# Adding the bias to the residual rows on GpSimd, two running sums on VectorE, and a new division of the mask seeds in a graph attention layer

## What was changed

`BY_SCALAR` goes from 17 tiles to 15, `BY_VECTOR` from 3 to 2, `VECTOR_ADDS` from one sum to two. GpSimd adds `bo` to the loaded residual rows in each step (before, it did so only after the last); VectorE then adds one tensor to the projection in place of two in a row. `x_res` is loaded again after `y` is made rather than after the first of the two additions. `TABLE` places the items anew. A branch for masks on GpSimd, which served no tile, is dropped.

```diff
 TABLE = [
...
+    (0, ("cols", 1, 1)), (0, ("fill", "q", 0)), (0, ("add", 1)), (2, ("fill", "k", 1)), (2, ("values", 6)),
+    (2, ("cols", 1, 0)), (3, ("max", 1, 1, 0)), (3, ("fill", "k", 3)), (5, ("max", 1, 1, 1)), (5, ("mask", 1, 2)),
+    (5, ("fill", "q", 3)), (6, ("fill", "k", 2)), (7, ("fill", "q", 1)), (7, ("max", 1, 1, 2)), (8, ("denoms",)),
+    (8, ("fill", "k", 0)), (10, ("turn", "denoms")), (10, ("max", 1, 1, 3)), (11, ("max", 1, 2, 0)), (11, ("bias",)),
+    (11, ("values", 7)), (11, ("drain",)), (12, ("recip",)), (12, ("max", 1, 2, 1)), (14, ("mask", 1, 3)),
+    (14, ("max", 1, 2, 2)), (14, ("values", 0)), (15, ("fill", "q", 2)), (15, ("max", 1, 2, 3)),
+    (17, ("max", 1, 3, 0)), (17, ("values", 1)), (17, ("max", 1, 3, 1)), (18, ("cols", 1, 3)), (19, ("max", 1, 3, 2)),
+    (20, ("add", 2)), (21, ("max", 1, 3, 3)), (21, ("divide",)), (21, ("shift",)), (23, ("q",)), (23, ("values", 2)),
+    (23, ("cols", 1, 2)), (23, ("add", 3)), (23, ("copy", "q")), (23, ("shift_row",)), (24, ("norm", 2)),
+    (24, ("low", "q")), (24, ("mask", 2, 0)), (24, ("add", 5)), (24, ("v",)), (25, ("k",)), (25, ("copy", "k")),
+    (25, ("add", 6)), (25, ("add", 7)), (25, ("low", "k")), (26, ("project",)), (27, ("copy", "v")),
+    (27, ("mask", 2, 1)), (27, ("values", 3)), (27, ("values", 4)), (28, ("max", 2, 0, 0)), (29, ("max", 2, 0, 1)),
+    (29, ("values", 5)), (29, ("stats",)), (29, ("max", 2, 0, 2)), (31, ("max", 2, 0, 3)), (31, ("pow",)),
 ]
-BY_VECTOR = (4, 7, 28)
-VECTOR_ADDS = (3,)
-BY_SCALAR = (5, 6, 8, 9, 10, 11, 12, 13, 17, 22, 23, 24, 25, 27, 29, 30, 31)
-EARLY = (5, 6, 8, 11, 13, 17, 24, 31)
+BY_VECTOR = (5, 9)
+VECTOR_ADDS = (3, 5)
+BY_SCALAR = (4, 10, 11, 12, 13, 16, 17, 18, 19, 24, 25, 26, 28, 30, 31)
+EARLY = (10, 11, 13, 17, 19, 24, 26, 31)
...
                 if item == ("scores", 2) and s == 0 or item[0] == "pow" and s < STEPS:
-                    sp.wait_ge(res_added, s)
+                    sp.wait_ge(y_ready, NB * s)
                     sp.dma_start(x_res[:], x_steps[s]).then_inc(res_loaded, 16)
...
+                if item == ("bias",):
+                    pool.wait_ge(res_loaded, 16 * s)
+                    pool.wait_ge(weights_loaded, 48)
+                    nc.gpsimd.tensor_tensor(x_res[:], x_res[:], bo_sb[:].unsqueeze(1).broadcast_to([P, NB, E]), ALU.add
+                                            ).then_inc(res_biased, 1)
...
                 if kind == "project":
-                    dve.wait_ge(weights_loaded, 48)
                     dve.wait_ge(norm_ready, NB * (s - 1))
...
-                        dve.wait_ge(res_loaded, 16 * s)
-                        nc.vector.tensor_tensor(projected, projected, x_res[:], ALU.add).then_inc(res_added, 1)
-                        dve.wait_ge(res_added, s)
-                        nc.vector.tensor_tensor(y[:], projected, bo_sb[:].unsqueeze(1).broadcast_to([P, NB, E]), ALU.add
-                                                ).then_inc(y_ready, NB)
+                        dve.wait_ge(res_biased, s)
+                        nc.vector.tensor_tensor(y[:], projected, x_res[:], ALU.add).then_inc(y_ready, NB)
```

More of the change, by code:

```diff
@@ L21 @@
 TABLE = [
[L22 to L31, removed]
@@ L32 @@
-    (23, ("add", 6)), (23, ("low", "k")), (23, ("add", 7)), (23, ("copy", "v")), (24, ("project",)),
-    (25, ("mask", 2, 1)), (26, ("values", 3)), (26, ("max", 2, 0, 0)), (27, ("max", 2, 0, 1)), (27, ("stats",)),
-    (28, ("values", 4)), (28, ("values", 5)), (29, ("max", 2, 0, 2)), (31, ("max", 2, 0, 3)), (31, ("pow",)),
-]
-BY_VECTOR = (4, 7, 28)
-VECTOR_ADDS = (3,)
-BY_SCALAR = (5, 6, 8, 9, 10, 11, 12, 13, 17, 22, 23, 24, 25, 27, 29, 30, 31)
-EARLY = (5, 6, 8, 11, 13, 17, 24, 31)
-GPSIMD_MASKS = ()
+    (0, ("cols", 1, 1)), (0, ("fill", "q", 0)), (0, ("add", 1)), (2, ("fill", "k", 1)), (2, ("values", 6)),
@@ L88, in build_kernel @@
              (6, ("k",)), (6, ("copy", "k")), (6, ("low", "k")), *((8 + h, ("fill", which, h)) for h in range(H) for which in "qk")]
-    AFTER = ([("denoms",), ("turn", "denoms"), ("values", LAST, MT - 1), ("recip",), ("drain",), ("norm", 2)]
+    AFTER = ([("bias",), ("denoms",), ("turn", "denoms"), ("values", LAST, MT - 1), ("recip",), ("drain",), ("norm", 2)]
              + [("divide", c) for c in range(NB)] + [("project",), ("stats",), ("pow",), ("norm", 1)])
@@ L258, in build_kernel @@
         recips_ready = sem("recips_ready")
-        res_added = sem("res_added")
         concat_ready = sem("concat_ready")
@@ L282, in stacks_full @@
             eng.wait_ge(stacks_loaded[h], 16 * (STACK_DMAS * b + STACK_DMAS // 2))
-        def by_gpsimd(s, item):
-            return item[2] in GPSIMD_MASKS and s >= 0
         def mask_free(eng, to, c):
@@ L405, in part @@
                     add_group(pool, nc.gpsimd, s, item[1])
[L406 to L411, removed]
                 if item[0] == "norm" and s - item[1] < LAST:
@@ L433, in part @@
                     nc.gpsimd.tensor_tensor(offset[:], minus_mean[:], rstd[:], ALU.mult).then_inc(offset_ready, 1)
[L434 to L439, removed]
             run(part)
@@ L588, in part @@
                         nc.scalar.copy((q_hi if what == "q" else k_hi)[:], job[slot][:]).then_inc(hi_ready, 1)
-                if kind == "mask" and not by_gpsimd(s, item):
+                if kind == "mask":
                     to, c = s + item[1], item[2]
@@ L694, in part @@
                                 dve.wait_ge(job_full[slot], uses(n) + 1)
-                            dve.wait_ge(res_biased, 1)
+                            dve.wait_ge(res_biased, STEPS)
                             half = job[slot][:, c // 2 * HALF:c // 2 * HALF + 2 * E].rearrange("p (c e) -> p c e", c=2)
```

## The program it belongs to

```python
Q, K, V = (einsum('bnd,hde->bhne', x, W) for W in (Wq, Wk, Wv))
scores  = einsum('bhne,bhme->bhnm', Q, K) / sqrt(32)
attn    = softmax(where(adj > 0, scores, -inf), axis=-1)
concat  = einsum('bhnm,bhme->bhne', attn, V)  # heads side by side
y       = x + concat @ Wo.T + bo
out     = (y - mean(y)) / sqrt(var(y) + 1e-5)   # over the 128 features
```

## Where the time went without the edit

| | before |
|---|---|
| median of 3 runs | 582.08 us (581.16 to 584.35) |
| profiled execution's own time | 581.25 us |
| its span | 579.4 us |
| PE busy | 539.9 us (93%) |
| PEld busy | 267.9 us (46%) |
| ACT busy | 506.8 us (87%) |
| DVE busy | 466.4 us (81%) |
| POOL busy | 431.4 us (74%) |
| chain that ended last, by engine | PE 81%, issue 7%, POOL 4% |

### One profiled run, no edit

The page is one execution under the profiler, slowest core; times in us unless marked ns, Lnnn a source line. Parts: engine busy times, 40 slices in busy tenths (PEclk is TensorE's granted clock), DMA queues, the critical chain, the costliest instruction groups (busy, mean ns, idle before and its releaser), DMA issues.

```text
span 579.4 us, 9615 instructions
## 1 busy us (share of the span) xinstructions
PE 539.9 (93%) x2824; PEld 267.9 (46%) x2824; DVE 466.4 (81%) x830; ACT 506.8 (87%) x907; POOL 431.4 (74%) x219
## 2 busy tenths in 40 slices
PE   5486799999999999999999999999999999899883
PEld 2233354545454454545544454545454554444331
DVE  1485577998889888989889888988999888888384
ACT  3033699999999999999999999999999999999991
POOL 5400457698896979697997979697988979798924
PEclk9656799999999999999999999999999999999998
DMA  3995686359955997369945997289744995331011
GB/s 138 213 248 132 162 203 164 94 140 231 205 137 112 212 230 187 86 160 257 186 128 115 229 223 182 58 186 259 164 145 115 231 207 137 110 75 39 2 36 37
DMA packets 111491, 89.45 MB, mean 154 GB/s; under 512 B 75984, under 2 KB 93008, under 8 KB 111440
## 3 DMA queue, kind: packets, MB, share of 16 engines
q1 hardware_dynamic: 110576, 87.13, 63.0%
q0 software_dynamic: 576, 1.57, 1.2%
q10 hardware_dynamic: 288, 0.13, 0.1%
HBM read 42.40 MB, written 4.46 MB: 81 GB/s over the span
## 4 chain that ended last, share of the span: by engine, by line
PE 81%; issue 7%; POOL 4%; SPq 3%; ACT 2%; DMA 2%; DVE 1%; ACTq 0%; POOLq 0%; DVEq 0%
PE job L494 22%; PE scores L469 20%; PE heads_acc L479 19%; PE scores L468 7%; PE job L500 5%; PE job L523 4%; SPq L314 2%; PE job L507 2%; PE job L535 2%; POOL prob_sums L328 2%; ACT probs L558 1%; DMA adj_in<-adj 1%; DMA wk_sb<-wk 1%; POOL concat L423 1%; POOL rstd L430 1%
## 5 line engine op out<-in xcount | busy, mean ns | idle before, releaser
L635 DVE CUSTOM_DVE_ANT_0 masked_scores<-job,mask 128x1024 bf16<-128x1024 f32 x256 | 302.7, 1219 | 24.1 <-PE job L494 21.2
L558 ACT ACTIVATE probs<-scores 128x512 f32<-128x512 f32 x512 | 281.8, 601 | 21.7 <-PE scores L469 17.9
L469 PE MATMUL scores<-q_stack,k_stack 97*128 97x512 f32 x512 | 228.0, 497 | 6.5 <-ACT scores L567 4.5
L328 POOL TENSOR_TENSOR prob_sums<-probs 128x2048 f32<-128x2048 f32 x30 | 138.1, 4602 | 104.2 <-ACT probs L558 101.4
L328 POOL TENSOR_TENSOR prob_sums<-prob_sums,probs 128x2048 f32<-128x2048 f32 x45 | 206.8, 4596 | 11.3 <-ACT probs L558 6.3
L494 PE MATMUL job<-k_stack,q_stack 96*128 96x512 f32 x512 | 178.7, 433 | 12.5 <-DMA k_stack<-k_lo 6.5
L567 ACT ACTIVATE scores<-mask_cols 128x512 f32<-128x512 bf16 x272 | 160.8, 616 | 3.3
L494 PEld LDWEIGHTS job<-k_stack,q_stack 96*128 96x128 f32 x512 | 95.2, 200 | 86.4 <-DVE row_max L635 37.4
L479 PE MATMUL heads_acc<-probs,values 128*32 128x512 f32 x1024 | 130.3, 604 | 0.0
L469 PEld LDWEIGHTS scores<-q_stack,k_stack 97*128 97x128 f32 x512 | 99.1, 194 | 66.2 <-ACT probs L558 32.1
L593 ACT ACTIVATE mask<-adj_in,masked 128x1024 bf16<-128x1024 int32 x64 | 73.5, 1150 | 22.8 <-DMA adj_in<-adj 16.6
(11 more groups left out here) (48 smaller groups left out, 282.1 us busy)
## 6 DMA issues: line engine op xcount, KB each, us to landing
adj_in<-adj SPq DMA_DIRECT2D x64, 512.0 KB, 4.3
q_stack<-q_hi SPq DMA_DIRECT2D x64, 128.0 KB, 4.2
k_stack<-k_hi SPq DMA_DIRECT2D x56, 128.0 KB, 2.7
x_t<-x_cols SPq DMA_DIRECT2D x8, 512.0 KB, 3.9
q_stack<-q_lo SPq DMA_DIRECT2D x32, 128.0 KB, 3.8
x_res<-x SPq DMA_DIRECT2D x16, 256.0 KB, 4.0
out<-y_norm SPq DMA_DIRECT2D x16, 256.0 KB, 3.0
k_stack<-k_lo SPq DMA_DIRECT2D x28, 128.0 KB, 3.2
```

The lines of the kernel that those rows point to most:

```text
L328: ops.tensor_tensor(prob_sums[:, i].rearrange("p h n -> p (h n)"), before.rearrange("p h n -> p (h n)"), probs[:, g % RING].rearrange("p h ...
L469: nc.tensor.matmul(bank[:], k_stack[par][:, h, mt * P:mt * P + P], q_stack[par][:, half, h, :], start=False, stop=True, skip_group_check=t ...
L558: nc.scalar.activation(probs[:, (t // H) % RING, t % H, :], scores[(s * TILES + t) % 3][:], ACT.Exp, scale=SCALE).then_inc(probs_ready, 1)
L635: nc.vector.tensor_tensor_reduce(out=masked_scores[:, slot, :], in0=job[slot][:], in1=mask[:, c, :], scale=1.0, scalar=LOWEST, op0=ALU.sub ...
```

## Expected

ScalarE was taken as the limit, with TensorE becoming it after the change: 1.18 - 0.69 = 0.49 us a step at most, 0.37 likely, over 15 steps 5.6 us, so 582.1 - 5.6 = 576.5 us, between 566 and 590 us.

## On the chip

New time over old: 1.0132, so slower.

The changed kernel takes 590.58 us (588.42 to 591.59, 4 runs) against 581.62 us for the kernel before, measured beside it: ratio 1.0132, 95% interval 1.0088 to 1.0176. It is slower by 9.0 us; 576.5 us was forecast, with 590 us as the upper bound. The profiled execution took 590.88 us, its span 589.1 us.

The account below looks back on a forecast made before the run.

Parts of the forecast that it names:

- ScalarE as the engine with the least room: Steady steps of 32 tiles: ScalarE works 32.4 and 32.2 us of 33 and is the limit, TensorE second, close behind.
- ScalarE's relief: Mask seeds on ScalarE: 15 banks instead of 17, at 0.59 us a seed, so ScalarE loses 1.18 us a step.
- The price of the matmuls: Three more banks a step seeded by mask matmuls on TensorE, 0.23 us each in the chain of waits: 0.69 us.
- The rival: TensorE is already the limit, ScalarE's relief buys nothing, 10.4 us are added: 592.5 us; slower by over 0.5% had 0.27.
- VectorE's second sum: One more sum of 2.3 us on VectorE holds back a few maxima, leaving 0.37 of 0.49 us gain a step.
- The bias on GpSimd: GpSimd drops a sum of 4.6 us and takes the bias, about a quarter of that: off the path.

## Review

### Why the prediction was wrong

**The cause of the outcome.** The kernel became slower by 9.0 us (581.62 to 590.58 us) because TensorE already set the length of a step, with little or no slack, and the new division gave it three more mask matmuls in each. With the mask matmul of three tiles left out of the changed kernel (their scores go unmasked) it took 581.91 us, 0.9992 (0.9964 to 1.0020) of the time before. In the old kernel, three mask matmuls issued twice in each step, with nothing else changed, brought 588.21 us, and three seeds fewer, whose banks TensorE then fills, 589.99 us. The mask matmuls carry the difference in all three.

**The step that failed: ScalarE as the engine with the least room.** The prediction took ScalarE, busy 32.4 and 32.2 us of 33, as the limit and TensorE as "second, close behind", since TensorE's reading of 33.00 hides short waits. It counted ScalarE's two seeds fewer as 1.18 us a step gained, less 0.69 us for TensorE. For that difference to be gained, TensorE needed 1.18 us of slack in each old step, and no row gave it any. Measured, it had at most 0.16 us: 0.69 us of repeated matmuls made the old step 0.53 us longer. The gain measured nothing. The changed kernel without the three matmuls keeps ScalarE's relief and is no faster than the kernel before; that kernel also has the new placement, so a small gain could hide behind a loss there, but the three seeds taken out of the old kernel brought nothing back either. In the changed kernel ScalarE's wait for scores between 149 and 479 us rose from 2.4 to 18.0 us: the freed time became idle time. A high busy share showed that ScalarE was nearly full, not that the next step waited for it. The chain of waits of the kernel before was a warning that was not used. Over the whole span, by engine, and over two steady steps, by line:

```profile
PE 81%; issue 7%; POOL 4%; SPq 3%; ACT 2%; DMA 2%; DVE 1%; ACTq 0%; POOLq 0%; DVEq 0%
```

```profile
by line: PE job L494 26.4%; PE scores L469 25.4%; PE heads_acc L479 23.9%; PE scores L468 8.7%; PE job L500 5.4%; PE job L523 5.3%; PE job L507 2.8%; PE job L535 2.8%
```

In the steady steps every listed line of the chain is TensorE's and none is ScalarE's. The chain rests on the same modelled ends as the reading of 33.00, so it pointed to TensorE; what showed it are the runs.

On reading TensorE, the Trainium skill ("Perfetto Trace Analysis", Identifying the Most-Contended Engine) holds that matmul busy share is a poor measure of the distance to the roofline, and that MFU (the share of the peak arithmetic that the matmuls reach) and the busy share of the weight loads are to be used instead. Here weight loads were busy 16.2 and 17.8 us of 33, about half, and yet three matmuls more or fewer moved each step by up to their full price; in this case the weight-load share did not tell that TensorE had no room.

**A size that was off: ScalarE's relief.** The 1.18 us a step came from two seeds at 0.59 us, the mean of their group. Over two steps ScalarE's busy time fell from 62.87 to 61.60 us, 0.64 us a step. So even with ScalarE as the limit there was probably less to gain than forecast; where the other half went was not followed.

**The price of the matmuls was right.** Forecast 3 x 0.23 = 0.69 us a step; taking three out of the changed kernel gave back 0.70 us a step. Adding three to the old kernel, by issuing them twice, cost 0.53 us a step and 6.3 us in all, so the old placement took in a quarter of it. The changed kernel's steps are 0.9 us longer than the old ones (32.1 us, where the prediction said about 33): 0.70 us are these matmuls, and 0.2 us remain, from the other tiles seeded, the sums, the bias or the placement. Which of them was not separated.

**The rival was right, and got too small a chance.** The prediction's way to the other side, TensorE as the limit, 10.4 us added and 592.5 us, has the mechanism and nearly the time (590.58 us). It had 0.27. That the time is so near is partly luck: the steps lost 0.2 us more than the matmuls explain, and the first turn of the denominators came 1.1 us earlier.

**VectorE's second sum: work as forecast, harm not.** It takes 2.3 us, as foreseen, but the prediction let it hold back maxima for a quarter of the gain. With that sum given back to GpSimd the steps stayed at 66.06 us a pair to the hundredth, and the kernel took 593.81 us. TensorE's weight loads waited for the maxima 16.8 us between 149 and 479 us both before and after; it is the maxima that waited for TensorE, 28.1 us instead of 2.7.

**The bias on GpSimd: as forecast.** One addition takes 1.28 us (about a quarter of a sum, as estimated), GpSimd's busy time fell by 3.4 us a step, and VectorE's additions to the projection are one of 0.68 us instead of two of 0.70. No run changed the bias alone, so that it is off the path is read from the near equal times of the changed kernel without the three matmuls, 581.91 us, and the kernel before, 581.48 us, not shown by itself.

### What to carry to other kernels

Between two nearly full engines, neither the busy share nor one engine's waits need tell which of them is the limit: here ScalarE was 98% busy and waited only 2.4 us in 330 us for TensorE, yet TensorE was 81% of the chain that ended last, and mask matmuls moved to it cost 0.64 to 0.70 us a step, about their price of 0.69 us. A forecast that takes one engine's relief less the other's added work has given that other engine slack, and should say from which row. A cheap test for it is to issue a few instructions of the suspected engine twice, or leave a few out, with everything else in place. Lists that say which engine does which tile and the table that places the rest are one schedule: the new lists on the old placement cost 55 us, and the old lists on the new placement 49 us.

### What the runs showed of the hardware that was not expected

In the changed kernel with one sum back on GpSimd, a GpSimd sum that met VectorE's sum took longer. First VectorE's sum, then two of GpSimd's, one that met no sum of VectorE and the one that met it (timeline by engine):

```profile
144.25 2.35 DVE L320 TENSOR_TENSOR prob_sums<-prob_sums,probs 128x2048 f32<-128x2048 f32 x1
```

```profile
136.90 4.60 POOL L320 TENSOR_TENSOR prob_sums<-prob_sums,probs 128x2048 f32<-128x2048 f32 x1
...
144.71 6.33 POOL L320 TENSOR_TENSOR prob_sums<-probs 128x2048 f32<-128x2048 f32 x1 [0.24 <-ACT probs L544]
```

The two overlap for 144.25 + 2.35 - 144.71 = 1.89 us, and GpSimd's sum is 6.33 - 4.60 = 1.73 us longer than one that runs by itself; VectorE's kept its 2.3 us. The Trainium skill ("SBUF — State Buffer", Summary: rules for kernel authors) says that where VectorE has two SBUF inputs and GpSimd reads SBUF, the second to issue is blocked until the first has finished. This trace agrees, with 1.73 of the 1.89 us: both sums take their inputs from SBUF, the memory that holds `prob_sums` and `probs`. It is no single case: the 30 sums of this form took 5.46 us on average in this run, and 4.60 us both in the kernel before and in the changed one.
